# Expert routing weights carried in the scattered rows instead of applied behind the experts

## The edit

The two weights of a row are computed unit by unit during the attention steps: GpSimd takes the difference of the two top logits, ScalarE its exponential, GpSimd adds one, and VectorE writes the reciprocal into word 129 of the row (the first choice's weight) and the product of the exponential less one with it into word 130 (second weight less first). A unit's scatters wait for both. In the expert part VectorE multiplies word 130 by a mask of second choices (`later`) and adds it to word 129, and ScalarE's copy out of PSUM, one of 256 columns before, becomes two of 128 columns scaled by word 129. The mask chain on VectorE behind the experts and ScalarE's weighting go; per group of the last part two additions remain.

```diff
--- before.py
+++ after.py
@@ -182,14 +182,11 @@
         starts = sb("starts", [P, E], I32)
         seat = sb("seat", [P, E, 2 * NCH])
         aside = sb("aside", [P, E * 2 * NCH, 1], I32)
-        from0 = sb("from0", [P, B])
-        from1 = sb("from1", [P, B])
-        oh = sb("oh", [P, B, E])
-        valid = sb("valid", [P, TOP_K, B])
-        pdiff = sb("pdiff", [P, B])
-        pe2 = sb("pe2", [P, B])
-        psumr = sb("psumr", [P, B])
-        prob = sb("prob", [P, TOP_K, B])
+        later = sb("later", [P, E * 2 * NCH, 1])
+        gap = sb("gap", [P, B, 1])
+        odds = sb("odds", [P, B, 1])
+        total = sb("total", [P, G, 1])
+
 
 
 
@@ -226,8 +223,8 @@
             s1 mx n1 nr n2 n3 nT_ps nT_out nT_clear pick_made s2 ex av va_in av_out nat rec cn_done cnT_ps cnT_out wo_ps
             x1_done st_done mv_done vare_done rstd_done xs_done xsT_ps xsT_out lg top_done
             idx_done ohg_done rkg_ps rkg_done carried rkm_done slot_sum slot_done
-            sc1 starts_done seat_sum aside_done ids_done prob_done rt rt2 pe_done w1_in w2_in w_high w_low bT_ps bT_high
-            bT_low h_ps hr_done sq_done y_ps y_out weighted added summed
+            sc1 starts_done seat_sum aside_done ids_done gap_done odds_done total_done weight_in_row late_part weight_done rt rt2 w1_in w2_in w_high w_low bT_ps bT_high
+            bT_low h_ps hr_done sq_done y_ps y_out added summed
             settled""".split()
         s = {n: sem(n) for n in names}
         q_in = [sem(f"q_in{i}") for i in range(NB)]
@@ -582,12 +579,27 @@
                 need(pool, s["xs_done"], b.times(1))
                 pool.tensor_tensor(rstd[:], vare[:], mhalf[:, 0:1], ALU.pow).then_inc(s["rstd_done"], 1)
 
+            def gaps(q):
+
+                b0, n = UNITS[q]
+                pool.wait_ge(s["top_done"], b0 + n)
+                pool.tensor_tensor(gap[:, b0:b0 + n], top8[:, b0:b0 + n, 1:2], top8[:, b0:b0 + n, 0:1], ALU.subtract
+                                   ).then_inc(s["gap_done"], 1)
+
+            def totals(q):
+
+                b0, n = UNITS[q]
+                pool.wait_ge(s["odds_done"], q + 1)
+                need(pool, s["weight_in_row"], 2 * q)
+                pool.tensor_scalar(total[:, 0:n], odds[:, b0:b0 + n], 1.0, None, ALU.add).then_inc(s["total_done"], 1)
+
             def scatter_unit(q, rows_):
 
                 b0, n = UNITS[q]
                 if 0 in rows_:
                     if q == 0:
                         pool.wait_ge(s["fills"], 16 * FILLS)
+                    pool.wait_ge(s["weight_in_row"], 2 * q + 2)
                     pool.wait_ge(s["slot_done"], q + 1)
                 for row in rows_:
                     b, k = b0 + row // TOP_K, row % TOP_K
@@ -600,6 +612,9 @@
 
             def step(j):
                 g, u, before_g = projecting(j)
+                q = counted(j + (-1))
+                if q is not None:
+                    totals(q)
                 deviation(j + (-2))
                 if u == 0 and before_g is not None:
                     third_q(before_g)
@@ -619,6 +634,9 @@
                     third_k(g)
                 if u == 3 and g is not None and g.base < NG - 1:
                     deviations(g + 1)
+                q = counted(j)
+                if q is not None:
+                    gaps(q)
 
             steps(step)
 
@@ -628,7 +646,7 @@
             def scatter(of, u):
                 if there(of, u):
                     if u == 0:
-                        pool.wait_ge(s["aside_done"], 1)
+                        pool.wait_ge(s["aside_done"], 2)
                     pool.wait_ge(br_in[u], of(16, 16))
                     ids = br[u][:, :, D:D + 1].bitcast(I32)
                     pool.tensor_tensor(ids, ids, aside[:, bass.ds(of(4 * NCH, 2 * u), 2), :], ALU.add
@@ -698,6 +716,12 @@
                 need(act, s["av"], b.times(4, c - 3))
                 act.activation(pr[c][:], bank[2 + c % 2][:], ACT.Exp, scale=SCALE).then_inc(s["ex"], 1)
 
+            def odds_of(q):
+
+                b0, n = UNITS[q]
+                act.wait_ge(s["gap_done"], q + 1)
+                act.activation(odds[:, b0:b0 + n], gap[:, b0:b0 + n], ACT.Exp).then_inc(s["odds_done"], 1)
+
             def maxima_out(b):
                 if not live(b):
                     return
@@ -732,6 +756,9 @@
             def step(j):
                 g, u, before_g = projecting(j)
                 exps(j, 0)
+                q = counted(j + (-1))
+                if q is not None:
+                    odds_of(q)
                 if u == 3 and g is not None:
                     first_q(g)
                 maxima_out(j + 1)
@@ -755,9 +782,6 @@
             steps(step)
 
 
-            act.wait_ge(s["rt2"], 2)
-            act.activation(pe2[:], pdiff[:], ACT.Exp).then_inc(s["pe_done"], 1)
-
 
             def weights_high(of, x):
 
@@ -785,19 +809,14 @@
                     v = u - 2
                     act.wait_ge(s["y_ps"], of(2 * NCH, v + 1))
                     need(act, put[v % NCH], of(64, 32 * (v // NCH)))
-                    act.copy(ys[v % NCH], bank[6 + v % 2][:, 0:2 * D].rearrange("p (t d) -> p t d", t=2)
-                             ).then_inc(s["y_out"], 1)
+                    act.wait_ge(s["weight_done"], of(2 * NCH, v + 1))
+                    for t in range(2):
+                        y = act.activation(ys[v % NCH][:, t, :], bank[6 + v % 2][:, t * D:(t + 1) * D], ACT.Copy,
+                                           scale=br[v % (2 * NCH)][:, t, D + 1:D + 2])
+                    y.then_inc(s["y_out"], 1)
 
             chunks(act, hidden, 2)
 
-
-            act.wait_ge(s["prob_done"], 2)
-            for g in range(NG):
-                act.wait_ge(ya_in[g], 16)
-                for t in range(G):
-                    y = ya[g][:, 0, t, :]
-                    act.activation(y, y, ACT.Copy, scale=prob[:, 0, G * g + t:G * g + t + 1]
-                                   ).then_inc(s["weighted"], 1)
 
 
         @block.vector
@@ -1015,6 +1034,20 @@
                     dve.tensor_reduce(slot[:, b0:b0 + n, :], rkm[:, 0:n].rearrange("p g (k e) -> p g k e", e=E), AX.X,
                                       ALU.add, apply_absolute_value=True).then_inc(s["slot_done"], 1)
 
+            def first_weights(q):
+
+                b0, n = UNITS[q]
+                dve.wait_ge(s["total_done"], q + 1)
+                dve.reciprocal(rows[:, b0:b0 + n, D + 1:D + 2], total[:, 0:n]).then_inc(s["weight_in_row"], 1)
+
+            def second_weights(q):
+
+                b0, n = UNITS[q]
+                dve.wait_ge(s["weight_in_row"], 2 * q + 1)
+                dve.scalar_tensor_tensor(out=rows[:, b0:b0 + n, D + 2:D + 3], in0=odds[:, b0:b0 + n], scalar=1.0,
+                                         in1=rows[:, b0:b0 + n, D + 1:D + 2], op0=ALU.subtract, op1=ALU.mult
+                                         ).then_inc(s["weight_in_row"], 1)
+
             def step(j):
                 g, u, before_g = projecting(j)
                 q = counted(j)
@@ -1026,7 +1059,12 @@
                 negative_max(j + 1, 2)
                 negative_max(j + 1, 3)
                 residual_statistics(second)
+                before_q = counted(j + (-1))
+                if before_q is not None:
+                    first_weights(before_q)
                 maxes(ahead, 1)
+                if before_q is not None:
+                    second_weights(before_q)
                 residual_moments(second)
                 sums(last)
                 if u == 0 and g is not None:
@@ -1074,9 +1112,11 @@
             dve.tensor_tensor(seat[:], seat[:], first_row[:].unsqueeze(2).to_broadcast([P, E, 2 * NCH]), ALU.add
                               ).then_inc(s["seat_sum"], 1)
             dve.wait_ge(s["seat_sum"], 1)
+            dve.tensor_scalar(later[:].rearrange("p c o -> p (c o)"), seat[:].rearrange("p e c -> p (e c)"), 0.0, None,
+                              ALU.is_ge).then_inc(s["aside_done"], 1)
             dve.tensor_scalar(aside[:].rearrange("p c o -> p (c o)"), seat[:].rearrange("p e c -> p (e c)"), 0.0, float(G),
                               ALU.is_ge, ALU.mult).then_inc(s["aside_done"], 1)
-            link(dve.tensor_tensor(pdiff[:], top8[:, :, 1], top8[:, :, 0], ALU.subtract))
+            dve.wait_ge(s["aside_done"], 2)
 
 
             def weights_low(of, x):
@@ -1092,6 +1132,10 @@
                     need(dve, s["h_ps"], of(4 * NCH, 2 * u - 2))
                     dve.tensor_tensor(bTl[u % 2][:], bank[u % 2][:, 0:CH], bTh[u % 2][:], ALU.subtract
                                       ).then_inc(s["bT_low"], 1)
+                    dve.wait_ge(br_in[u], of(16, 16))
+                    more = br[u][:, :, D + 2:D + 3]
+                    dve.tensor_tensor(more, more, later[:, bass.ds(of(4 * NCH, 2 * u), 2), :], ALU.mult
+                                      ).then_inc(s["late_part"], 1)
                 if there(of, u - 1):
                     v = u - 1
```

(33 more changed lines are left out.)

## What the kernel has to compute

```python
x = x + xattn(layernorm(x), ctx, ...)      # 32 blocks of 128 rows, 128 wide, 16 heads
xf = layernorm(x).reshape(N, C)            # N = 4096, C = 128
logits = xf @ w_g.T                        # E = 8 experts
top_logits, top_idx = top_k(logits, 2)
router_probs = softmax(top_logits)
# rank of each (row, choice) in its expert: all first choices come before the second ones
rank = ...
valid = rank < capacity                    # capacity = 1280
probs_masked = router_probs * valid
buf = zeros(E, capacity, C).at[top_idx, clip(rank)].add(xf * valid)
h = square(relu(einsum('ecd,edf->ecf', buf, c_fc)))      # f = 512
expert_out = einsum('ecf,efd->ecd', h, c_proj)
out = sum(expert_out[top_idx, rank] * probs_masked, axis=1)
return x + out
```

## The kernel as it stood

| | |
|---|---|
| median of 3 runs | 458.93 us (456.27 to 460.6) |
| the profiled execution | 460.69 us, span in the trace 458.9 us |
| busy share of the span | PE 80%, DVE 65%, POOL 53%, ACT 49% |
| 294 to 430 us (experts) | PE busy 135.98 of 136.00 us, granted clock 0.99; DVE 75.24, ACT 76.80, POOL 81.66 us |
| 260 to 292 us | PE busy 12.00 of 32.00 us, POOL 20.14 us, granted clock 0.61 |
| 431 to 459 us | DVE busy 16.93, ACT 10.94 us, DMA share 0.67 |

### One profiled run, no edit

One profiled execution on the slowest core, in us unless ns is written; L12 is line 12 of the kernel. 1 busy time (PEld: TensorE's weight loads), 2 busy tenths in 40 slices (PEclk: granted clock), 3 DMA queues, 4 the chain that ended last, 5 costly groups with the idle time before them and its releaser, 6 DMA issues.

```text
span 458.9 us, 12476 instructions
## 1 busy us (share of the span) xinstructions
PE 368.4 (80%) x4283; PEld 321.1 (70%) x4283; DVE 300.5 (65%) x920; ACT 222.9 (49%) x508; POOL 241.2 (53%) x351
## 2 busy tenths in 40 slices
PE   2444699999999999999979851499999999999700
PEld 1332487778777777777868640499999999999700
DVE  6742668798888989878867443155555555555547
ACT  2112156565656556465645430265565565565344
POOL 2835513242285675747474777146566566566600
PEclk9999999999999999999999775599999999999955
DMA  5979978999587986759690111523342342341078
GB/s 140 349 232 171 304 232 191 271 244 279 122 204 146 204 168 111 185 131 204 105 214 25 43 38 47 140 83 89 102 126 76 88 127 86 96 126 46 28 271 279
DMA packets 80260, 70.27 MB, mean 153 GB/s; under 512 B 6365, under 2 KB 68071, under 8 KB 80208
## 3 DMA queue, kind: packets, MB, share of 16 engines
q1 hardware_dynamic: 75600, 61.20, 54.1%
q0 software_dynamic: 4608, 8.40, 5.8%
HBM read 31.50 MB, written 39.26 MB: 154 GB/s over the span
## 4 chain that ended last, share of the span: by engine, by line
PE 34%; issue 30%; POOL 22%; DVE 7%; DMA 3%; ACT 1%; SPq 1%; POOLq 1%; DVEq 0%; ACTq 0%
PE bank L1392 15%; POOL slots_d L594 12%; PE bank L1356 4%; PE bank L1357 4%; PE bank L1358 4%; PE bank L1366 2%; DVE xr L1135 2%; POOL vare L580 2%; POOL kp L511 1%; POOL rstd L583 1%; DVE xnA L833 1%; POOL rstdA L497 1%; POOL va L572 1%; POOL qp L516 1%; PE bank L1173 1%
## 5 line engine op out<-in xcount | busy, mean ns | idle before, releaser
L643 POOL DMA_INDIRECT result_d<-rows x80 | 78.5, 981 | 55.5 <-issue 55.2
L890 DVE TENSOR_REDUCE mxt<-bank 128x4 f32<-128x512 f32 x128 | 87.1, 682 | 23.2 <-PE bank L1215 21.4
L699 ACT ACTIVATE pr<-bank 128x512 f32<-128x512 f32 x128 | 75.2, 596 | 42.7 <-PE bank L1230 42.2
L1392 PE MATMUL bank<-w,v_all 128*128 128x128 f32 x640 | 77.6, 275 | 0.0
L1392 PEld LDWEIGHTS bank<-w,v_all 128*128 128x128 f32 x640 | 74.7, 192 | 0.0
L594 POOL DMA_INDIRECT slots_d<-rows,slot x64 | 65.0, 1016 | 17.1 <-issue 16.8
L1229 PE MATMUL bank<-qs,ks 96*128 96x128 bf16 x512 | 70.7, 224 | 2.5 <-issue 2.5
L1230 PE MATMUL bank<-nT,pick 96*128 96x128 bf16 x512 | 70.6, 223 | 0.0
L1101 DVE SCALAR_TENSOR_TENSOR v_all<-bank,v_all 128x512 f32<-128x512 f32 x80 | 54.6, 691 | 22.1 <-ACT v_all L780 20.9
L780 ACT ACTIVATE v_all<-bank 128x512 f32<-128x512 f32 x80 | 47.8, 598 | 17.4 <-PE bank L1358 13.1
L1229 PEld LDWEIGHTS bank<-qs,ks 96*128 96x128 bf16 x512 | 54.9, 108 | 0.2 <-ACT pr L699 0.2
(11 more groups left out here) (135 smaller groups left out, 686.5 us busy)
## 6 DMA issues: line engine op xcount, KB each, us to landing
slots_d<-empty SPq DMA_DIRECT2D x40, 264.0 KB, 7.0
qs<-q_stack_d SPq DMA_DIRECT2D x16, 384.0 KB, 5.9
ks<-k_stack_d SPq DMA_DIRECT2D x16, 384.0 KB, 7.9
rows<-slots_d SPq DMA_DIRECT2D x40, 132.0 KB, 2.8
result_d<-zeros SPq DMA_DIRECT2D x8, 512.0 KB
k_stack_d<-kp SPq DMA_DIRECT2D x8, 384.0 KB, 8.1
q_stack_d<-qp SPq DMA_DIRECT2D x8, 384.0 KB
w<-in_L_ffn_c_fc SPq DMA_DIRECT2D x9, 256.0 KB
```

The source lines that it names most:

```text
L643: pool.indirect_dma_start(result_d, bass.IndirectOffsetOnAxis(ap=br[v % (2 * NCH)][:, t, D:D + 1].bitcast(I32), axis=0), ys[v % NCH][:, t, ...
L699: act.activation(pr[c][:], bank[2 + c % 2][:], ACT.Exp, scale=SCALE).then_inc(s["ex"], 1)
L890: dve.tensor_reduce(mxt[b.base % 2][:, HC * c:HC * c + HC], bank[c % 2][:].rearrange("p (h k) -> p h k", h=HC), AX.X, ALU.max).then_inc(s[ ...
L1392: mm = pe.matmul(bank[6 + i][:, t * D:(t + 1) * D], sq[i][:, f * CH + t * P:f * CH + (t + 1) * P], w2[w][:, f * D:(f + 1) * D], start=f == ...
```

## Measured

Slower: a run takes 2.2% more time than it did.

| | before | after |
|---|---|---|
| median | 457.6 us (456.06 to 460.6, 4 runs) | 468.24 us (466.26 to 469.43, 4 runs) |
| ratio to before | | 1.0219, 95% interval 1.017 to 1.0269 |
| span in the trace | 458.9 us | 466.6 us |

The change made the kernel slower by about 2%, outside the range that was given. Where the difference arose is read from marks that both traces have: the start of GpSimd's `rstd` of a block (L583 before, L580 after), the last scatter issue into `slots_d`, and the last result issue into `result_d`.

What follows compares the result with a forecast made beforehand. Bounds: TensorE in attention and experts, GpSimd's scatters just before the experts, VectorE and DMA at the end. Sum: 458.9 + 4.4 + 0.5 + 0.3 - 2.2 = 461.9 us; forecast 461.7 us, range 457 to 467 us.

Steps and rivals of the forecast that it cites:

- The steady steps: Attention steps, where TensorE sets the pace: VectorE waiting for GpSimd's sum adds some 0.5 us in all.
- The last units: Before the experts: rounds of 1.4 us for each of the last two units, 0.8 us for the two ahead; 4.4 us.
- The experts: Expert loop: two evictions add 0.27 us, but ScalarE waits 0.29 us for TensorE; 0, plus 0.3 us at the drain.
- The end: Last part: two additions per group save up to 3.0 us; with the DMA full, 2.2 us counted.
- The rival: Attention steps: rounds cost 2 us each and stall six steady units 1 us each; near 467 us; slower by over 1%: 0.33.

## Review

### Why the prediction was wrong

The forecast was 461.7 us, 0.6% more than before; measured were 468.24 us against 457.6, a ratio of 1.0219 (1.017 to 1.0269). The direction was right; the size was not, and the time lies above the range, which ended at 467 us.

**The main cause** is the round that computes a unit's weights during the attention steps: GpSimd takes a difference, ScalarE the exponential, GpSimd a sum, VectorE a reciprocal and a product, and each engine executes in order. With all of these operations and their waits taken out, and the rest of the change left in, the kernel took 457.71 us against 456.88 before, ratio 0.9982 (0.9938 to 1.0025): the whole loss went.

**The steady steps: the term that failed.** The prediction put them at 0.5 us in all, where VectorE waits for the sum, beside a pace that TensorE sets. They cost 3.5 us in the five units between block 7 and block 24 alone (113.88 us against 110.37, from GpSimd's `rstd` of the one block to that of the other), 0.7 us a unit. ScalarE takes the exponential behind the step's first score exponential, so the sum comes late, and VectorE stands idle at the reciprocal, 0.53 us in the typical unit, with the next maxima queued behind it. The maximum starts 0.71 us late, and TensorE stands still for 0.55 us before a transpose of what VectorE makes later in the step; the kernel before has no such wait between 120 and 225 us. The pieces were measured apart: ScalarE's exponential alone changed nothing (110.34 us), VectorE's two operations alone cost 0.56 us for the five units (110.92 us), so 2.9 of the 3.5 us come with the round through the other engines. That VectorE's wait is what costs them is read from these rows; GpSimd, which waits too, waited another 1.03 us for VectorE behind the sum and so didn't hold the step up.

That TensorE sets the pace was no ground for a small term. It was busy for 94.87 of 100 us between 100 and 200 us before, so nearly every standstill that VectorE passes on to it is lost. From 120 to 225 us, with 0.7 us lost in each of four units in that stretch, the rows before and after are (the columns are PE, PEld, DVE, ACT and POOL busy, clock, DMA share and GB/s; PEld are the weight loads):

```profile
120.00:225.00 105.00, 99.63 (x1523) 81.27 (x1524) 90.53 (x340) 63.11 (x148) 66.67 (x98) 1.00 0.76 162
```

```profile
120.00:225.00 105.00, 97.08 (x1490) 78.77 (x1483) 88.15 (x338) 61.88 (x148) 66.89 (x103) 1.00 0.76 161
```

TensorE's idle time rose from 5.4 to 7.9 us, about what the four units lost. The Trainium skill, page "Trainium Kernel Development and Optimization", section Best Practices, judges the distance to roofline by the useful arithmetic and the weight loads' busy share, not by the matmuls' busy share. In this trace the two shares stand apart, 97.08 and 78.77 of 105 us, but both fell by 2.5 us with the change, so either of them shows this loss.

**A standstill counts, and so does the place.** With the reciprocal and the product moved down to where VectorE waits for GpSimd anyway, the kernel took 464.71 us; the idle time in the steady steps was gone but 2.2 of the 3.5 us stayed (112.58 us from block 7 to 24). The operations now stood ahead of the row and the index that TensorE's transpose awaits, and TensorE's wait for that index between 120 and 225 us was 4.0 us, against 2.5 us in the changed kernel and 1.2 us without weight operations. The same two operations cost 0.11 us a unit at their first place when their input was there. That this one wait explains all of the 2.2 us is argued, not shown.

**The last units: the mechanism right, the size short.** The prediction said that GpSimd can take the difference only behind its queued scatters and the scatters only behind the round, 1.4 us each for the last two units. It was 3.5 us for the two (13.38 us from block 31's statistics to the last scatter, against 9.84), 1.65 us more from one issue to the next across a round, and 1.3 us in place of 0.8 for the unit ahead of them (7.40 us from block 30 to 31 against 6.07). For the unit ahead of that one, also put at 0.8 us, the step from block 28 to 29 took 1.1 us more than without weight operations (5.32 us against 4.21, at a granted clock of 1.00 in both). Together that is 5.9 us, where the prediction had 4.4; the 1.1 us are the least certain part, as this step also varies between traces. With GpSimd out of the round, so that it only scattered, the stretch behind block 31 took 10.84 us and the kernel 463.96 us.

**The experts: right.** From the last scatter to the last result issue 149.18 us before and 149.24 after. ScalarE's two evictions, 0.62 us in place of 0.37, fit into the 0.29 us in which it had waited for TensorE.

**The end: over-valued.** The prediction counted 2.2 us back, of 3.0 us that VectorE saves. VectorE did finish 2.6 us earlier after the last result issue (17.35 us against 19.98), yet from that issue to the end it took 22.48 us against 22.75: 0.3 us back. With the last part of before put back into the changed kernel it was 23.19 us, 0.7 us more, and the whole kernel took 468.57 us. Both differences lie within the spread of six traces with the new last part, 21.63 to 23.33 us. The DMA share is 1.15 up to 464 us, 2.5 us behind VectorE's last addition: of the 6.3 MB that are loaded and stored there, some are still under way then, and VectorE's work was nearly hidden behind them. The prediction named the full DMA and still gave three quarters of the gain to VectorE.

**The rival** that it named, rounds that stall the steady steps because VectorE waits in order for GpSimd's sum, near 467 us, has the mechanism that was found. Its sizes were 2 us a round and 1 us a steady unit; measured were 1.65 us (across a round, from scatter issue to scatter issue) and 0.7 us. It was taken for the less likely case.

**The sum against the kernel without weight operations**, in the two traces, 466.6 and 456.3 us: 3.5 us in blocks 7 to 24, 3.7 us in blocks 24 to 31, 3.5 us behind it, and -0.2, -0.1 and -0.2 us at the start, in the experts and at the end. The 3.7 us are 1.1 us in the step of block 29 and 1.3 us in that of block 31, less 0.5 us in the step from block 24 to 25, 1.7 us in the step from 25 to 26 and 0.1 us elsewhere. In the step from 25 to 26 a standstill of TensorE falls differently from run to run (last section), so the 1.7 us can't be put down to the change.

### What to carry to other kernels

Small work that is taken off a visible tail and put into a steady pipeline isn't free because the busiest engine looks full: what counts is whether an in-order engine stands still with something queued behind it that the pipeline awaits. Before placing a cross-engine chain, find the place of each link in its engine's order and ask when its input arrives; a consumer goes behind the time at which its input is really there, and ahead of nothing that another engine awaits (no run here found a place that meets both). And where the DMA share is about 1 until after the last arithmetic, shortening the arithmetic moves the end by little: VectorE was done 2.6 and 3.0 us earlier in two comparisons, and the end came 0.3 and 0.7 us earlier, no more than traces of one last part differ.

### What was not expected of the hardware

TensorE stands still once, about 240 us in, in the middle of a group of products and with nothing to wait for that the profile shows: 2.51 us in the kernel before, 2.43 us in the changed one, 1.61 to 2.24 us in five of the experiments, and not at all in the run that had only ScalarE's exponential of the round. In the changed kernel:

```profile
240.74 0.27 PE L1256 MATMUL bank<-qs,ks 96*128 96x128 bf16 x1 [2.43 <-issue]
```

The granted clock from 240 to 245 us was then 0.54 (0.73 before), the lower of the two levels, 1.2 GHz, for most of that stretch, while in the run without the standstill it was 1.00 from 240 to 252 us. But a low stretch isn't tied to the standstill: the run without it fell to 0.60 from 255 to 260 us, and the run with only VectorE's two operations stood still for 2.23 us at 238 us, kept 1.00 from 240 to 250 us and fell to 0.50 from 255 to 260 us:

```profile
255.00:260.00 5.00, 5.00 (x64) 3.72 (x63) 1.79 (x11) 2.00 (x5) 2.40 (x4) 0.60 0.08 27
```

```profile
255.00:260.00 5.00, 4.99 (x48) 3.95 (x46) 1.71 (x10) 2.21 (x5) 4.10 (x7) 0.50 0.13 44
```

The step from block 25 to block 26 took 9.70 us before, 11.73 after, 10.03 without weight operations and 5.68 in the run without the standstill: up to 6 us between kernels whose code hardly differs there. The step from 28 to 29 differs as well, 4.20 to 7.50 us over the eight traces. What causes the standstill, and what sets where the clock falls, is open. The two are the reason why single traces were compared stretch by stretch and not by their spans, and probably why the run with the exponential alone ended below all others.
